# One attention and expert layer on one core: the six-part key and query stacks, with each part written to DRAM once and the repetition made by six strided reads

### Which function is being tuned?

```python
Q = (X @ Wq.T + bq).reshape(B, S, H, d_head) * scale      # X is the layer-normed input
K = (X @ Wk.T + bk).reshape(B, S, H, d_head) * scale
V = (X @ Wv.T + bv).reshape(B, S, H, d_head)
scores = jnp.einsum('bqhd,bkhd->bhqk', Q, K)
scores = jnp.where(causal[None, None], scores, -jnp.inf)
attn = jax.nn.softmax(scores.astype(jnp.float32), axis=-1)
out = jnp.einsum('bhqk,bkhd->bqhd', attn, V).reshape(B, S, D) @ Wo.T + bo
# experts
expert_idx = jnp.argmax(probs, axis=-1); expert_weight = jnp.max(probs, axis=-1)
h = jnp.einsum('nd,erd->ner', x_flat, A)
y = jnp.einsum('ner,eor->neo', h, B) / RANK
ffn = take_along_axis(y, expert_idx) * expert_weight
x = x + out + ffn
```

### What does the change do?

In the kernel before, the scratch of an item holds six copies for each row of a head: q as parts 0, 1, 2, 0, 1, 0 and k as 0, 0, 0, 1, 1, 2, written by transfers of 384, 256 and 128 KB. Now the scratch holds three, the parts as they lie in SBUF, and one transfer of 384 KB writes them. The reading transfer of 768 KB becomes six of 128 KB; transfer s takes the part that `PART_OF` names for it and fills the 16 partitions s, s+6, s+12, ... of the stack. Content and layout of the stacks are the same. The waits count accordingly: 16 for the scratch, 96 for the stack.

```diff
+    PART_OF = {"q": (0, 1, 2, 0, 1, 0), "k": (0, 0, 0, 1, 1, 2)}
-        scratch = nc.dram_tensor("stack_scratch", (2 * C * 2, H // C, DH, PARTS, HALF), BF16, kind="Internal").ap()
+        scratch = nc.dram_tensor("stack_scratch", (2 * C * 2, H // C, DH, 3, HALF), BF16, kind="Internal").ap()
             def to_scratch(i):
-                w = kq_items[i][0]
                 sp.wait_ge(s_parts, i + 1)
-                to = scratch[i].rearrange("h d s n -> (h d) s n")
-                src = parts[:, i % NPT]
-                if w == "q":
-                    for s0, n in ((0, 3), (3, 2), (5, 1)):
-                        sp.dma_start(to[:, s0:s0 + n, :], src[:, 0:n, :]).then_inc(s_scr[i], 16)
-                else:
-                    for s0, p0, n in ((0, 0, 3), (3, 1, 2), (5, 2, 1)):
-                        sp.dma_start(to[:, s0:s0 + n, :], src[:, p0:p0 + 1, :].broadcast_to([P, n, HALF]))\
-                          .then_inc(s_scr[i], 16)
+                sp.dma_start(scratch[i].rearrange("h d s n -> (h d) s n"), parts[:, i % NPT]).then_inc(s_scr[i], 16)
 
             def to_stack(i):
                 w, c, j = kq_items[i]
-                sp.wait_ge(s_scr[i], 48)
-                sp.dma_start(stack[w][0:KR, c * 8:c * 8 + 8, j * HALF:(j + 1) * HALF],
-                             scratch[i].rearrange("h d s n -> (d s) h n")).then_inc(s_stack[i], 16)
+                sp.wait_ge(s_scr[i], 16)
+                for s in range(PARTS):
+                    sp.dma_start(stack[w][s:KR:PARTS, c * 8:c * 8 + 8, j * HALF:(j + 1) * HALF],
+                                 scratch[i, :, :, PART_OF[w][s]].rearrange("h d n -> d h n")).then_inc(s_stack[i], 16)
                 if i >= NPT:
-                    act.wait_ge(s_scr[i - NPT], 48)
+                    act.wait_ge(s_scr[i - NPT], 16)
                 if i == 0 or mx_tiles[i - 1][0] != u:
                     for n in stacks_of(u):
-                        pe.wait_ge(s_stack[n], 16)
+                        pe.wait_ge(s_stack[n], 16 * PARTS)
```

### What does the profiler show before the change?

The page is one execution under the profiler, slowest core; times in us unless marked ns, Lnnn a source line. Parts: engine busy times, 40 slices in busy tenths (PEclk is TensorE's granted clock), DMA queues, the critical chain, the costliest instruction groups (busy, mean ns, idle before and its releaser), DMA issues.

```text
span 221.2 us, 3521 instructions
## 1 busy us (share of the span) xinstructions
PE 192.3 (87%) x1220; PEld 100.2 (45%) x1220; DVE 153.8 (70%) x461; ACT 107.5 (49%) x161; POOL 32.2 (15%) x62
## 2 busy tenths in 40 slices
PE   0386998776996997889999999999999999999983
PEld 0265696434553444443344453244444342456551
DVE  1787679996787379978878798877888777212232
ACT  0337464022553370116855376638474587565940
POOL 8119000000021121000012100220011201223220
PEclk9999999996699699999999999999999999999999
DMA  6790899979286360000000000000000000000112
GB/s 191 222 211 23 294 247 308 214 206 252 74 247 144 145 145 1 0 1 4 0 0 0 6 1 0 0 4 0 0 3 3 0 5 1 1 3 0 47 50 95
DMA packets 18275, 17.41 MB, mean 79 GB/s; under 512 B 3562, under 2 KB 17202, under 8 KB 18258
## 3 DMA queue, kind: packets, MB, share of 16 engines
q1 hardware_dynamic: 18258, 17.19, 28.1%
HBM read 9.71 MB, written 7.34 MB: 77 GB/s over the span
## 4 chain that ended last, share of the span: by engine, by line
PE 69%; DVE 19%; DMA 4%; issue 3%; ACT 3%; POOL 0%; SPq 0%; DVEq 0%; ACTq 0%
PE bank L1112 16%; PE bank L1005 15%; PE st L1091 13%; PE bank L894 6%; DVE masked L821 6%; PE bank L989 6%; PE st L894 5%; DVE pm L819 2%; PE bank L1076 2%; DMA q_stack<-mrow 2%; DMA x_sb<-in_L_attn_X 2%; PE bank L1038 2%; DVE stats L722 1%; DVE xnT L744 1%; PE bank L900 1%
## 5 line engine op out<-in xcount | busy, mean ns | idle before, releaser
L695 ACT ACTIVATE prob<-st 128x1024 f32<-128x1024 f32 (+3 forms) x96 | 73.6, 812 | 48.1 <-PE st L1091 48.0
L821 DVE CUSTOM_DVE_ANT_0 masked<-bank,causal 128x128 bf16<-128x128 f32 (+3 forms) x128 | 60.0, 485 | 9.9 <-PE bank L1005 9.4
L1005 PE MATMUL bank<-k_stack,q_stack 96*128 96x512 bf16 (+3 forms) x192 | 55.9, 337 | 8.9 <-DVE pm L821 5.6
L819 DVE TENSOR_REDUCE pm<-bank 128x1 f32<-128x512 f32 x64 | 44.1, 688 | 14.4 <-PE bank L1005 13.7
L595 POOL TENSOR_SCALAR_AFFINE_SELECT prob<-prob 128x512 f32<-128x512 f32 x32 | 20.3, 635 | 170.5 <-ACT prob L695 170.5
L1091 PE MATMUL st<-q_stack,k_stack 98*128 98x512 bf16 (+3 forms) x192 | 43.5, 332 | 1.7 <-DMA q_stack<-mrow 1.7
L1112 PE MATMUL bank<-prob,v_aug 128*32 128x512 f32 (+3 forms) x400 | 41.2, 489 | 0.1
L1005 PEld LDWEIGHTS bank<-k_stack,q_stack 96*128 96x128 bf16 x192 | 16.2, 98 | 54.8 <-DVE pm L821 34.3
L1091 PEld LDWEIGHTS st<-q_stack,k_stack 98*128 98x128 bf16 x192 | 17.3, 99 | 11.8 <-DMA q_stack<-mrow 1.9
L989 PE MATMUL bank<-b_T,hmT 128*128 128x256 f32 x64 | 17.0, 387 | 0.0
L894 PE MATMUL bank<-a_T,xnT 128*128 128x512 f32 x48 | 15.8, 450 | 0.0
(11 more groups left out here) (116 smaller groups left out, 176.6 us busy)
## 6 DMA issues: line engine op xcount, KB each, us to landing
stack_scratch<-parts SPq DMA_DIRECT2D x8, 384.0 KB, 3.8
k_stack<-stack_scratch SPq DMA_DIRECT2D x4, 768.0 KB, 5.8
q_stack<-stack_scratch SPq DMA_DIRECT2D x4, 768.0 KB, 6.4
stack_scratch<-parts SPq DMA_DIRECT2D x8, 256.0 KB, 3.8
x_sb<-in_L_attn_X SPq DMA_DIRECT2D x2, 512.0 KB, 4.5
stack_scratch<-parts SPq DMA_DIRECT2D x8, 128.0 KB, 4.7
out_dram<-x_sb SPq DMA_DIRECT2D x4, 256.0 KB, 2.1
prob<-in_L_ffn_A SPq DMA_DIRECT2D x1, 512.0 KB, 7.0
```

What stands on the lines that cost most here:

```text
L695: nc.scalar.activation(prob[:, s % NP, 2 * hp:2 * hp + 2, 0:w], st[hp][:, :, 0:w], ACT.Exp)\
L819: nc.vector.reduce_max(pm[:, u % 2, 0, h, b:b + 1], src[:, 0:w], AX.X).then_inc(mx_taken, 1)
L821: nc.vector.tensor_tensor_reduce(out=masked[:, i % 2, 0:w], in0=src[:, 0:w], in1=causal[:, HALF - w:HALF], scale=1.0, scalar=LOW, op0=ALU. ...
L1005: nc.tensor.matmul(mx_bank[i % 2][:, 0:w], stack["q"][0:KR, hh, qb * P:(qb + 1) * P], stack["k"][0:KR, hh, k0:k0 + w], start=True, stop=Tr ...
```

### How long did it take before?

| what | value |
|---|---|
| median of three runs | 222.28 us |
| the profiled execution's own time | 223.15 us |
| its span | 221.2 us |
| mean granted TensorE clock | 0.977 |
| busy: TensorE / VectorE / ScalarE / GpSimd | 192.3 / 153.8 / 107.5 / 32.2 us |
| transfers | 18,275 packets, 17.41 MB; 9.71 MB read from HBM, 7.34 MB written to it |

### Did it help?

The kernel after the change took 219.2 us, the median of four runs (219.01 to 219.63), against 222.43 us for the kernel before. The profiled execution took 219.01 us, its span is 217.3 us and its mean granted clock 0.992, where the span before was 221.2 us. The execution before that was profiled took 223.15 us, 0.7 us over the median of its kernel, so the two spans lie 3.9 us apart where the medians lie 3.2 us apart.

What follows compares the result with a forecast made beforehand. The prediction took TensorE and VectorE, not the transfers, to bound the kernel. From 222.28 us it took 0.7 for less waiting and clock and added 0.3 for the start: about 221.9 us, range 219.6 to 224.6 us.

Steps and rivals of the forecast that it cites:

- Where the change acts: Attention part, 30 to 37 us: only the transfer of the second unit's maximum rows holds TensorE, 1.7 us.
- The start of the read: Seventh item on the sync queue: one smaller write lands by 64 us, so its stack reads start some 2 us earlier.
- The six issues: Seventh item's reads on the sync queue: 0.33 to 0.65 us each, 2.0 to 3.9 us together, ending at 66 to 68 us.
- The rows' transfer: Second unit's maximum rows: 3 to 4 us instead of 4.62 us, issued up to 1.2 us later; 0 to 1.5 us less waiting.
- The clock: TensorE after its wait for the second unit's maximum rows: a gain of at most a few tenths of a us.
- The charge for the start, 0.3 us: Kernel start: five more issues for each of two items may delay the queries' stack up to a microsecond; 0.3 us added.
- The way to slower: Read issues of 0.65 us or more delay first stack 2 us, maximum rows 1 us: about 225 us; slower by over 1%: 0.16.

### Why was the prediction wrong?

The forecast was 221.9 us, in a range of 219.6 to 224.6 us; measured were 219.2 us.

The main cause of the measured gain: in the kernel before, TensorE stood for the transfer of the second unit's maximum rows, because a 768 KB read of a stack had been issued 0.6 us ahead of it on the same queue, and then ran at its lower clock. The change lets that read start 3.6 us earlier, so that the rows' transfer no longer ends last. Exchanging only the order of these two transfers in the kernel before, with all bytes unchanged, gave 218.58 us, as much as the whole change (219.2 us) against 222.4 to 222.8 us before. Making the read late again in the changed kernel gave 224.74 us.

- **Where the change acts.** The prediction named the right place: the only transfer of the attention part that held TensorE was that of the second unit's maximum rows. This held, and it is 3.4 of the 3.9 us of span between the two profiled executions: 1.82 us of standing and 1.55 us of clock.
- **The start of the read.** It was forecast 2 us earlier, by a write that would land at 64 us. The write had landed by 62.49 us, so the read started 3.6 us earlier. From the start of the write's issue to its landing the prediction allowed some 3.6 us, and it took 2.3 us (60.16 to 62.49 us).
- **The six issues.** Forecast at 0.33 to 0.65 us each, 2.0 to 3.9 us for six. Measured 3.77 us, at the upper end. They ended at 66.26 us, 0.2 us after the maximum rows were ready, so the rows went out 0.2 us late. That cost TensorE nothing, as the rows landed 0.8 us before their scores started.
- **The rows' transfer.** It was forecast to take 3 to 4 us, with "0 to 1.5 us less waiting", and entered in the sum together with the clock as 0.7 us. This is the step that failed first. From the start of the second of their two issues to their landing the rows took 4.62 us before and 1.74 us after (67.00 to 68.74 us), and the wait of 1.67 us went away whole. The landings say why: the rows landed 0.4 us after the read that lay ahead of them, before (71.61 and 71.97 us) as after (68.33 and 68.74 us). So the read, issued 3.6 us earlier and landed 3.3 us earlier, took the rows with it. With nothing ahead of them, in the kernel before with the order exchanged, they took 1.69 us: after the change next to nothing of the delay is left.
- **The clock.** Forecast at "at most a few tenths". It was 1.55 us, nearly as much as the standstill, and it is the second step that failed. The row that says so was there before: 0.79 of full clock from 72 to 80 us, right behind the standstill. A clock of 0.79 means that some 3.4 of the 8 us ran at half speed (0.5 x 3.4 + 1.0 x 4.6 = 6.3 = 0.79 x 8), and work that takes 3.4 us at half speed takes 1.7 us at full. With the 1.67 us of standing this makes 3.4 us, and 222.28 - 3.4 gives 218.9 us, close to what was measured. That the standstill costs the clock is shown by two pairs of kernels. Without it, by the exchanged order alone, the kernel before kept its clock at 1.00 from 72 to 76 us. With a standstill of 2.74 us, made by holding the read back, the changed kernel fell to 0.50 over the same 4 us. Seven useless matmuls ahead of the wait in the kernel before brought it from 222.78 to 221.19 us, which agrees.
- **The charge for the start, 0.3 us.** The first maximum matmul came at 35.56 us instead of 35.45 us, and the next ones waited for VectorE as before, so nothing was lost, and the 0.3 us in the sum were charged for nothing. The danger was real, though: with six reads behind the old writes the queries' stack was late and TensorE stood 1.1 us for it at 36.5 us.
- **The way to slower.** It was said that reads of 0.65 us each would hold back the small transfers, about 225 us. With the reads made six and the writes left as before this is just what the chip did: 226.22 us. In the full change the single write, earlier by 3.6 us at the place that counts, pays for the 3.4 us more that the reads' issue takes there.

Two statements of the Trainium skill bear on this. "DMA: Bandwidth & Descriptors", section "Queues, rings and completion order", says that transfers of one issuing engine share one ring on each DMA engine and that descriptors are consumed in ring order. The traces agree: with the rows issued ahead of the read the DMA share was 0.01 while they moved and they took 1.69 us, and behind it they took 4.62 us. "TensorE: Matmul & The Clock Gate", section "HAM oscillation — how this bites in real kernels", says that a wait for a transfer can leave the work behind it to run at 1.2 GHz. The traces agree: 1.66 us without a matmul were followed by 4 us at a granted clock of 0.57, and no such drop came in the kernels without the standstill. The waits in that section's example are of 3 to 5 us; here less was enough.

What stays open: TensorE was also 0.63 us ahead before the place of the wait, 0.1 us of it from the start on and 0.5 us from 50 to 60 us, where the granted clock was 0.83 and not 0.66. The kernel with only the order exchanged shows a like lead (these maximum matmuls start at 68.95 us, not 69.85 us), and so does the one with the seven useless matmuls (68.64 us), which up to that place is the kernel before. So the smaller traffic isn't needed for it, and it can come from one execution to the next; what sets it was not tried. The kernel before scatters from 220.45 to 224.18 us over its runs and the changed one from 219.01 to 219.63 us, and only one execution of each has a trace. In the kernel with the seven useless matmuls, whose transfers are those of the kernel before, the rows landed 0.8 us after TensorE was free for them, so the standstill is not 1.67 us in every execution; how it varies was not measured. Nor was it separated whether the single write lands sooner because it is half the bytes or because it is one transfer.

### What carries over to other kernels?

A small transfer that the bottleneck engine waits for is worth more than megabytes that nobody waits for: look at what was issued on its queue just ahead of it, and change that order first, which here took two lines of code and gave all of the gain. Price a standstill of TensorE together with the stretch of low clock behind it: a granted clock of 0.57 over the next 4 us means that this work would have taken about 2.3 us at full clock. Both times that a standstill was put beside its absence, the clock cost nearly as much as the standing: 1.55 us for 1.82 us, and 2.53 us for 2.90 us. Splitting a transfer into more issues takes time of the issuing queue, and is only free where the queue has that time before the next urgent transfer.

### What did the runs show of the hardware that was not expected?

The issue of a read doesn't go by its bytes. One of 96 rows and 768 KB took 0.32 us of the sync queue, one of 48 rows and 384 KB 0.45 us, and one of 16 rows that lie six partitions apart and 128 KB 0.60 us (medians of one trace each). A transfer of 4 KB took 0.58 us.

A small transfer behind six reads of 128 KB, each issued 0.64 us after the other, landed 1.7 us after its issue, and behind a single read of 768 KB 4.6 us after it. With no read ahead of it, it took 1.7 us too. That is no gain in itself: behind the six, the small one is also issued over 3 us later, once they have had their time at the queue (3.77 us).
